# Later constants, adapters before the query weights, six early feed-forward heads, 21 matmuls a step, attention added in eighths

**Profile.** The page is one execution under the profiler, slowest core; times in us unless marked ns, Lnnn a source line. Parts: engine busy times, 40 slices in busy tenths (PEclk is TensorE's granted clock), DMA queues, the critical chain, the costliest instruction groups (busy, mean ns, idle before and its releaser), DMA issues.

```text
span 1008.7 us, 15888 instructions; the slowest of 8 cores (1000.1 to 1008.7 us)
## 1 busy us (share of the span) xinstructions
PE 932.6 (92%) x6280; PEld 464.6 (46%) x6280; DVE 506.6 (50%) x686; ACT 211.7 (21%) x137; POOL 52.7 (5%) x75
## 2 busy tenths in 40 slices
PE   1579799796999999999999999999999999999996
PEld 1245444343847644854844444444444443444442
DVE  4437322333653633352047776777777777743221
ACT  1626400041031230000000233222333222233100
POOL 1000100000000000000000000000000010001040
PEclk9889899988999999999999999999999999999999
DMA  9989999999999999998536755666567999777899
GB/s 238 241 240 192 135 223 222 266 241 271 328 298 283 328 237 272 273 312 170 112 67 153 145 133 124 119 146 135 106 124 146 172 189 171 153 155 139 169 180 161
DMA packets 89544, 195.90 MB, mean 194 GB/s; under 512 B 40832, under 2 KB 53888, under 8 KB 72960
## 3 DMA queue, kind: packets, MB, share of 16 engines
q0 software_dynamic: 16880, 63.74, 41.3%
q1 hardware_dynamic: 59280, 111.43, 35.9%
q10 hardware_dynamic: 13312, 19.73, 6.6%
HBM read 214.03 MB, written 32.77 MB: 245 GB/s over the span
## 4 chain that ended last, share of the span: by engine, by line
PE 68%; DMA 22%; DVE 4%; issue 3%; ACT 1%; DVEq 0%; ACTq 0%; SPq 0%
PE pb L434 42%; DMA stage<-wq 14%; DMA xt<-x_in 5%; PE pb L458 4%; PE sc L458 4%; PE pb L546 3%; DMA scr_k<-qkev 3%; PE pb L418 3%; PE sc L531 2%; PE sc L509 2%; PE pb L360 2%; PE sc L418 1%; PE sc L535 1%; PE pb L440 1%; DVE bst L695 1%
## 5 line engine op out<-in xcount | busy, mean ns | idle before, releaser
L434 PE MATMUL pb<-xnT,w 128*128 128x512 bf16 x2048 | 472.8, 379 | 0.0
L434 PEld LDWEIGHTS pb<-xnT,w 128*128 128x128 bf16 x2048 | 190.7, 98 | 226.3 <-issue 14.5
L663 ACT ACTIVATE ex<-sc 128x2048 bf16<-128x2048 f32 x64 | 120.1, 1877 | 439.2 <-PE sc L535 434.8
L846 DVE TENSOR_REDUCE mbuf<-sc 128x16 bf16<-128x2048 f32 x64 | 146.5, 2289 | 79.8 <-PE sc L509 79.5
L733 DVE TENSOR_TENSOR stage<-stage 128x1024 f32<-128x1024 f32 x64 | 78.2, 1224 | 152.5 <-DMA stage<-wq 152.4
L766 DVE SCALAR_TENSOR_TENSOR jb<-pb,fb_sb,jb 128x512 f32<-128x512 f32 x64 | 47.7, 745 | 87.5 <-PE pb L440 84.5
L360 PE MATMUL pb<-w,xnT 128*128 128x512 bf16 x256 | 63.8, 412 | 13.1 <-issue 5.9
L458 PE MATMUL sc<-w,xnT 128*128 128x256 bf16 x512 | 59.0, 278 | 11.5 <-DVE w L745 11.5
L418 PE MATMUL pb<-xnT,w 128*128 128x512 bf16 x256 | 58.7, 392 | 5.1 <-DVE qkev L682 5.1
L458 PEld LDWEIGHTS sc<-w,xnT 128*128 128x128 bf16 x512 | 51.0, 100 | 19.8 <-issue 12.4
L458 PE MATMUL pb<-w,xnT 128*128 128x256 bf16 x512 | 56.5, 273 | 0.0
(11 more groups left out here) (62 smaller groups left out, 561.3 us busy)
## 6 DMA issues: line engine op xcount, KB each, us to landing
stage<-wq SPq DMA_DIRECT2D x64, 1024.0 KB, 13.5
w<-wall POOLq DMA_DIRECT2D x48, 1024.0 KB, 12.6
out<-jb SPq DMA_DIRECT2D x54, 256.0 KB, 7.5
jb<-xr SPq DMA_DIRECT2D x51, 256.0 KB, 8.0
xt<-x_in SPq DMA_DIRECT2D x8, 1024.0 KB, 18.7
xt<-x_in ACTq DMA_DIRECT2D x8, 1024.0 KB, 24.1
out<-att POOLq DMA_DIRECT2D x13, 512.0 KB, 17.0
out<-att POOLq DMA_DIRECT2D x4, 1024.0 KB, 18.5
```

The source lines that it names most:

```text
L434: t.matmul(bank(6 + half), ring[slot][:, i * P:(i + 1) * P], xnT[:, i * TPC + half * 512:i * TPC + (half + 1) * 512], start=(i == 0), stop ...
L663: a.activation(ex[b % 2][:], sc[:], AF.Exp, scale=QSCALE).then_inc(s_exp, 1)
L846: v.reduce_max(mbuf[tile % 2][:].rearrange("p (g i u) -> p i g u", g=4, i=8)[:, n % 8], sc[:].rearrange("p (g u e) -> p g u e", g=4, u=4), ...
```

**Timings so far.**

| | before |
| --- | --- |
| median of 3 timed runs | 1031.16 us (1015.12 to 1066.57) |
| profiled execution | 1010.29 us |
| its span on the slowest core | 1008.7 us (cores 1000.1 to 1008.7) |
| TensorE matmuls busy | 932.6 us (92%), 6280 instructions |
| VectorE busy | 506.6 us (50%) |
| ScalarE busy | 211.7 us (21%) |
| chain that ended last | PE 68%, DMA 22%, DVE 4%, issue 3%, ACT 1% |
| HBM | read 214.03 MB, written 32.77 MB: 245 GB/s |

**Task.**

```python
xn = _layernorm(x, axis=-1)
# _L0_attn_ref, per token: 32 query heads, 8 key and value heads of width D = 128
q = jnp.einsum('bse,edh->bsdh', x, Wq) + bq
k = jnp.einsum('bse,edh->bsdh', x, Wk) + bk
v = jnp.einsum('bse,edh->bsdh', x, Wv) + bv
k = jnp.repeat(k, SCALE, axis=-1)
v = jnp.repeat(v, SCALE, axis=-1)
scores = jnp.einsum('bsdh,bseh->bsde', q, k) / np.float32(np.sqrt(D))
attn = jax.nn.softmax(scores, axis=-1)
out = jnp.einsum('bsde,bseh->bsdh', attn, v)
# _L0_ffn_ref: a 4096x4096 layer and a rank-16 adapter chosen by batch
y = jnp.einsum('bsd,od->bso', x, weight) + bias
lo = jnp.einsum('bsr,bor->bso', jnp.einsum('bsd,brd->bsr', x, A), Bw) * LORA_SCALE
return y + jnp.where(use_lora, lo, jnp.zeros((), dtype=y.dtype))
# the block
x = x + _L0_attn_ref(xn, ...) + _L0_ffn_ref(xn, ...)
```

**Modification.** The loads of seven constants (key bias 512 KB, six small ones) are issued from ScalarE behind the first token tile's normalization, no longer ahead of it. The write of the ones column into the values' tile moves behind the key evacuations. A fourth value head runs ahead of the adapters and the first query pair, six units run between pairs 2 and 3 (four before), and six more ahead of the last pair (six before), twelve early units in all (NPRE 6, ten before). A step carries 12 + 9 feed-forward matmuls, 12 + 8 before. The query weights' sums on VectorE are spread otherwise between the evacuations. The accumulating DMAs of the second half go by token columns 512 to 768, 768 to 896 and 896 to 1024 (before: 512 to 768 and 768 to 1024), and up to two are issued per weight load once their step is due.

```diff
--- before.py
+++ after.py
@@ -21,8 +21,8 @@
 NB = 64
 LAG = 9
 STEPS = NB + LAG + 1
-NPRE = 5
-G0, G1, G2 = 44, 12, 8
+NPRE = 6
+G0, G1, G2 = 44, 12, 9
 NBUF = 4
 VB = (0, 6)
 QB = 2
@@ -269,7 +269,7 @@
             for i in range(NBUF):
                 sy.wait_ge(s_js[i], 16 * (64 // NBUF))
             parts = [{u // 8 for u in range(half, 64, 2) if not late[u]} for half in range(2)]
-            sy.wait_ge(s_acc, 16 * (len(parts[0]) + 2 * len(parts[1])))
+            sy.wait_ge(s_acc, 16 * (len(parts[0]) + 3 * len(parts[1])))
 
 
         @block.gpsimd
@@ -311,9 +311,10 @@
 
             groups = [[[u for u in range(8 * j + half, 8 * j + 8, 2) if not late[u]] for j in range(8)]
                       for half in range(2)]
-            first = [grp for grp in groups[0] if grp]
-            second = [grp for grp in groups[1] if grp]
-            third = list(second)
+
+            adds_due = [(44, grp, 0, 512) for grp in groups[0] if grp]
+            for due, lo, hi in ((60, 512, 768), (68, 768, 896), (STEPS, 896, TPC)):
+                adds_due += [(due, grp, lo, hi) for grp in groups[1] if grp]
             for h in range(NH):
                 m = 8 + h
                 if h < 3:
@@ -321,16 +322,11 @@
                 else:
                     g.wait_ge(s_fu, 2 * (h - 2))
                 g.dma_start(out=ring[m % 3][:], in_=wall[16 + h]).then_inc(s_w[m % 3], 16)
-                if h >= 3 and step_of[2 * h - 5] >= 60 and second and not first:
-                    add_attention(second.pop(0), 512, 768)
-                elif h >= 3 and step_of[2 * h - 5] >= 44 and first:
-                    add_attention(first.pop(0), 0, 512)
-            for grp in first:
-                add_attention(grp, 0, 512)
-            for grp in second:
-                add_attention(grp, 512, 768)
-            for grp in third:
-                add_attention(grp, 768, 1024)
+                for _ in range(2 if h >= 3 else 0):
+                    if adds_due and step_of[2 * h - 5] >= adds_due[0][0]:
+                        add_attention(*adds_due.pop(0)[1:])
+            for due, grp, lo, hi in adds_due:
+                add_attention(grp, lo, hi)
 
 
         @block.tensor
@@ -466,18 +462,18 @@
                     for i in range(33):
                         ff_matmul(u, i)
 
-            for j in range(3):
+            for j in range(4):
                 value_head(j)
             adapters()
             query_pair(0)
-            value_head(3)
             value_head(4)
+            value_head(5)
             query_pair(1)
-            for j in range(5, 8):
-                value_head(j)
-            early_units(0, 4)
+            value_head(6)
+            value_head(7)
+            early_units(0, 6)
             query_pair(2)
-            early_units(4, 2 * NPRE)
+            early_units(6, 2 * NPRE)
             query_pair(3)
 
 
@@ -555,14 +551,6 @@
             for tt in range(3):
                 a.dma_start(out=xt[tt][:, 2048:4096],
                             in_=x_in[tt * P:(tt + 1) * P, 2048:4096]).then_inc(s_xr[tt], 16)
-            a.dma_start(out=bkb[:], in_=bk_d).then_inc(s_bk, 16)
-            a.dma_start(out=cst[:], in_=cst_d).then_inc(s_small, 16)
-            a.dma_start(out=bv[:], in_=bv_d).then_inc(s_small, 16)
-            a.dma_start(out=bq[:], in_=bq_d).then_inc(s_small, 16)
-            a.dma_start(out=fb[:], in_=fb_d).then_inc(s_small, 16)
-            a.dma_start(out=lsi[:], in_=lsi_d).then_inc(s_small, 16)
-            a.dma_start(out=bsel[:], in_=bsel_d).then_inc(s_small, 16)
-
             def kq_store(e):
                 a.wait_ge(s_kqev, e + 1)
                 if e < 16:
@@ -594,6 +582,14 @@
                     a.wait_ge(s_nA, tt + 1)
                     a.dma_start(out=xt[tt % 3][:, 2048:4096],
                                 in_=x_in[(tt + 3) * P:(tt + 4) * P, 2048:4096]).then_inc(s_xr[tt % 3], 16)
+                    if tt == 0:
+                        a.dma_start(out=bkb[:], in_=bk_d).then_inc(s_bk, 16)
+                        a.dma_start(out=cst[:], in_=cst_d).then_inc(s_small, 16)
+                        a.dma_start(out=bv[:], in_=bv_d).then_inc(s_small, 16)
+                        a.dma_start(out=bq[:], in_=bq_d).then_inc(s_small, 16)
+                        a.dma_start(out=fb[:], in_=fb_d).then_inc(s_small, 16)
+                        a.dma_start(out=lsi[:], in_=lsi_d).then_inc(s_small, 16)
+                        a.dma_start(out=bsel[:], in_=bsel_d).then_inc(s_small, 16)
                 for k in range(4):
                     a.wait_ge(s_tr, 4 * tt + k + 1)
                     a.activation(xnT[:].rearrange("p (c t) -> p c t", t=TPC)[:, 8 * k:8 * k + 8, tt * P:(tt + 1) * P],
@@ -625,16 +621,16 @@
                     a.activation(dst, bank(VB[j % 2] + half), AF.Identity,
                                  bias=bv[:, j:j + 1]).then_inc(s_vev, 1)
 
-            for j in range(3):
+            for j in range(4):
                 value_evac(j)
             for e in range(16, 20):
                 kq_store(e)
-            value_evac(3)
             value_evac(4)
+            value_evac(5)
             for e in range(20, 24):
                 kq_store(e)
-            for j in range(5, 8):
-                value_evac(j)
+            value_evac(6)
+            value_evac(7)
 
             def early_turn(u):
 
@@ -645,11 +641,11 @@
                     a.wait_ge(s_js[w % NBUF], 16 * (w // NBUF))
                     a.dma_start(out=jb[w % NBUF][:], in_=xr_d[w]).then_inc(s_jl[w % NBUF], 16)
 
-            for u in range(4):
+            for u in range(6):
                 early_turn(u)
             for e in range(24, 28):
                 kq_store(e)
-            for u in range(4, 2 * NPRE):
+            for u in range(6, 2 * NPRE):
                 early_turn(u)
             for e in range(28, 32):
                 kq_store(e)
@@ -718,15 +714,14 @@
                     v.reduce_sum(nle[:], cle[:], axis=AX).then_inc(s_sel, 1)
                     v.wait_ge(s_sel, 3)
                     v.tensor_scalar(hm[:], cst[:, 36:37], nle[:, 0:1], None, ALU.is_equal).then_inc(s_sel, 1)
-                if tt == 6:
-                    v.wait_ge(s_nA, 6)
-                    v.memset(vall[:].rearrange("p (t n) -> p t n", n=9)[:, :, 8], 1.0).then_inc(s_const, 1)
                 if tt == 3:
                     kq_evac(0)
                 if tt >= 3:
                     kq_evac(tt - 2)
             kq_evac(6)
             kq_evac(7)
+            v.wait_ge(s_nA, 6)
+            v.memset(vall[:].rearrange("p (t n) -> p t n", n=9)[:, :, 8], 1.0).then_inc(s_const, 1)
 
             def q_pair(q):
                 v.wait_ge(s_sg[q % 4], 16 * (q // 4 + 1))
@@ -777,28 +772,27 @@
             q_weights(0, 6)
             for e in range(8, 12):
                 kq_evac(e)
-            q_weights(6, 8)
+            q_weights(6, 7)
             for e in range(12, 16):
                 kq_evac(e)
-            q_weights(8, 20)
+            q_weights(7, 19)
             xa_evac()
-            at = 20
-            for e, to in ((16, 22), (17, 24), (18, 25), (19, 27), (20, 35), (21, 37), (22, 39), (23, 40)):
+            at = 19
+            for e, to in ((16, 21), (17, 22), (18, 24), (19, 26), (20, 33), (21, 34), (22, 35), (23, 36)):
                 q_weights(at, to)
                 at = to
                 kq_evac(e)
-            for u, to in enumerate((48, 50, 51, 53)):
+            for u, to in enumerate((42, 43, 45, 46, 47, 48)):
                 q_weights(at, to)
                 at = to
                 unit(u)
-            for e, to in ((24, 54), (25, 56), (26, 57), (27, 58)):
+            for e, to in ((24, 49), (25, 50), (26, 51), (27, 52)):
                 q_weights(at, to)
                 at = to
                 kq_evac(e)
-            for u in range(4, 2 * NPRE):
-                if at < 64:
-                    q_weights(at, at + 2)
-                    at += 2
+            for u in range(6, 2 * NPRE):
+                q_weights(at, at + 2)
+                at += 2
                 unit(u)
             for e in range(28, 32):
                 kq_evac(e)
```

**After the run.** New time over old: 1.0276, so slower.

The changed kernel is slower: 1.0276 times the kernel before (95% interval 1.0228 to 1.0324), medians 1043.3 us against 1023.14 us. A median holds every execution; the ratio leaves out those in which one half of the chip ran at a lower clock. The profiled execution took 1042.62 us (1010.29 before).

A forecast was written before the change was run, and what follows sets the result against it. TensorE was taken to bound the kernel wherever it isn't waiting, so only idle time could go. 1010.3 - 6 - 2 + 2 = about 1004 us as profiled, a little more for timed runs: 1007 us predicted, range 990 to 1028.

The forecast's parts named there:

- The wait of the first query pair goes, and a smaller one comes at the second: Ahead of the steps: a 13.98 us value head covers the first 9.64 us wait; new wait some 5 us; net about 6 gained.
- Constants loaded later gain nothing, since the wait on query weights behind them takes it back: At the start: first tiles arrive a little earlier, but the following wait on query weights takes that back.
- 21 matmuls a step take about 2 us of the idle time: In the steps: TensorE idles 6.4 of 431 us; one more matmul a step may take 2 us of that.
- The last additions cost 0 to 5 us: At the end: leftover cover shrinks from about 56 to 26 us; halved additions should just end with the last store.
- The strongest way to the other side: At the end: additions cost by packets, some 8,000 run about 25 us past the last matmul, 1022 us; over 2% slower 0.13.

**Why the prediction was wrong.**

The forecast added up -6 us ahead of the steps, -2 in them and +2 at the end; the profiles show +3.8, +11.3 and +9.1 (means of the eight cores, moved work taken out). The main cause of the slowdown is the new order of the accumulating DMAs on GpSimd's queue (below: the additions). With one 1 MB addition per weight load instead of two, and with the additions of units 57 and 59 moved behind all others, the changed kernel fell from 1038.41 to 1017.79 us on one chip, from 1.0196 to 1.0035 times the kernel before. The same two edits brought 28.5 us on another chip (1043.65 to 1015.19 us), with VectorE's sums placed early in both. The second cause is those sums. That they made the wait of the last query pair is shown: it was 11.4 us on the mean of the cores with the sums late, and nothing in both kernels with the sums early. Its price is only estimated: with all three repaired the ratio was 0.9937, 0.0098 below that with the additions alone, or some 10 us, but these two ratios come from two chips.

Point by point:

- *The wait of the first query pair goes, and a smaller one comes at the second.* Right, with about the right size. On the mean of the cores the first pair waited 8.0 us before and not at all after; the second 2.2 and then 3.8 us. That is a net gain of 6.4 us, 6 were forecast, and up to the last pair the kernel was 9.9 us ahead.
- *Constants loaded later gain nothing, since the wait on query weights behind them takes it back.* The outcome agrees, but the wait was another one: on the slowest cores the second group of keys ended 6.3 us earlier, and the second value head began at 202.71 us in place of 201.27, because the evacuation of the keys ahead of it waited for stores of earlier keys (20.3 us in three waits). No run undid this part alone.
- *The forecast stopped at the second pair.* This is the first step that failed. The diff also moves VectorE's sums behind later evacuations, and the forecast put no price on that. Each sum frees the buffer of a later load, so sums behind an evacuation that waits for TensorE hold back the loads. The bill comes more than a hundred microseconds later, at the last pair, which had been free of waits: 5.2 to 17.5 us on the eight cores, none on any with the sums early. The kernel before had 48 pieces summed ahead of the first early unit, the change 42; both numbers stand in the diff.
- *21 matmuls a step take about 2 us of the idle time.* Right in itself and too small. With the additions issued singly the steps took 441.1 to 441.3 us in three kernels; the 428.4 us of before and 74 matmuls of 0.216 us make 444.4, so a little over 3 us were gained.
- *The additions were priced only at the end.* The second step that failed; with the next one it makes the larger part of the loss. The diff lets up to two additions follow a weight load, and the forecast named no cost for that. In the steps the doubled additions lengthened the waits of TensorE: its wait for VectorE's maximum went from 3.0 to 3.8 us a core to 11.6 to 16.8, and the steps from 441.3 us (additions singly) to 455.7. The link is the 128 KB loads of query and key planes: beside doubled 1 MB additions the longest of each kind took 22.5 to 32.0 us, with single ones 15.8 to 19.6, in the kernel before 14.7 to 16.6 (slowest cores). VectorE's masking, its maximum and TensorE wait behind them. The Trainium skill, "DMA: Bandwidth & Descriptors", section "Issuing engines are not separate DMA queues", says that transfers started by different engines run on the same 16 DMA engines and interleave. The trace agrees: the load that took 30.42 us, against a median of 4.0, was issued by SyncE, the additions by GpSimd.
- *The last additions cost 0 to 5 us.* Mis-sized: 9.1 us on the mean (6.6 us from the last matmul to the end before, 15.7 after). The forecast reckoned with shorter cover and with packets, but most of it was a wait in GpSimd's own order: it stood 20.25 us for the store of unit 59 with seventeen additions to issue. With that group last, and nothing else changed, the end came 8.7 us behind the last matmul. The Trainium skill, "DMA: Bandwidth & Descriptors", section "Anatomy of one DMA — SWDGE (gpsimd) path", says that a semaphore wait of a DMA is served on the issuing sequencer before dispatch; this is the form seen here, one unmet wait of 20.25 us holding all later additions back.
- *The strongest way to the other side* (half-sized packets pass the last matmul by 25 us, 1022 us) named the right place, but not the mechanism. In stretches with hardly anything but additions on GpSimd's queue, 972 to 1002 us before and 1005 to 1030 us after, that queue moved 3.95 MB in 3,989 packets at a share of 97.9% and 3.20 MB in 6,450 packets at 121.5% (packet times overlap, so a share can pass 100%). That is 0.118 and 0.075 us of an engine for a packet, so at half the size 1.28 times the cost by bytes, not twice; in bytes the queue moved 132 and 128 GB/s. This may be behind what remains at the end: 7.0 to 8.9 us behind the last matmul in the three kernels with that group last, 6.6 before.

What stays open: the part ahead of the steps. With the same code there, the steps began at 528 to 531 us in three profiles and at 544 to 546 in two, taken in one series of runs on another chip. The two fell back by about 6 us up to the first query pair, by about 6 more at the second, whose wait was 8.5 and 9.3 us on the mean of the cores in place of 3.1 to 3.8, and by some 4 at the last. What makes this was not found. In that series each repair by itself left the ratio between 1.022 and 1.031, while all three brought it to 0.9937. The traces show each wait going with its edit; the times of single repairs in that series do not show it, and no unaltered copy ran beside them. An estimate from that series' own parts (mean start 545.2 us, steps 458.6, leftover 27.4, end 17.0) puts the unaltered kernel at about 1048 us on the mean of the cores; the single repairs had means of 1032.5, 1029.3 and 1041.1 us there and all three together 1002.0, so about 16, 19 and 7 us each, near the 46 of all three. Nor does a run show that the gain of some 6 us reaches the start of the steps: no gain would be 513.0 + 14.2 = 527.2 us, and with the sums early they began at 529.1 and 524.5 us, both in the series with the long part ahead.

**What to carry to other kernels.**

An instruction that frees a buffer also decides when the next load can go: when it moves behind a wait for another engine, look for the bill where the last of those loads is needed, not where it moved. A DMA queue fed in program order should carry its entries in the order in which their conditions come true; one entry that waits for a late store holds up all that are ready. And bulk transfers that nobody waits for can hold up the small loads that the main loop does wait for; here it paid to issue them singly.

**What the runs showed of the hardware.**

- A wait of TensorE costs more than its length. From 480 to 500 us, of which it waited 17.49, the granted clock was 0.65, and from 500 to 516 us, when it worked again, 0.80: part of each stretch was granted at 1.2 GHz, the rest at 2.4. The 112 matmuls right behind the wait took 15.24 us, and 112 of the same kind behind a wait of 3.45 us took 12.39.
- At the end GpSimd issued fifteen additions in a row and the last two only 14.1 us later (two rows of eight, and then a gap of 14.5 to 18.8 us, in the three kernels with the last group moved), though on these slowest cores the profile shows nothing that they waited for. On other cores of the changed kernel it names a unit's store, but the stores on which these two additions depend had been waited for earlier in the queue. What holds the queue there was not tried.
- Beside the doubled additions the issue itself was slow: at 842.69 and 849.78 us SyncE took 6.99 and 14.07 us to issue one transfer each, where most of its issues in these rows took 0.3 to 0.6 us.
- One core in one profile (both repairs of the additions, sums late) stood 33.0 us in the second group of keys, because VectorE waited 52.3 us for one 128 KB store of keys; no other core of that run did. It ended at 1014.5 us, but another core without such a wait ended at 1014.4, so the time of that run does not hang on this store.
